# Graph network kernel: one-hot comparisons of sources as 16-bit differences in wide chunks, zeroing in pieces, last two blocks as a pair

## What was changed

- Second layer: ScalarE writes, for each of the five chunks, the difference between the chunk's first node number (per partition) and the source as 16 bits (`srcx`, two slots). VectorE makes all five chunks, each by one `tensor_tensor` `is_equal` of 128x640 against a constant of block offsets (`block_at`). ScalarE's `Square` and `Relu` are gone.
- The four register loads of an addition are moved among the picks, `select1` and `picked` of the step before.
- Between the layers: the zeroing of `big` goes in eight pieces after first-layer steps and four small ones at the end, all on VectorE (before: two on VectorE, one on GpSimd). The last two blocks are finished as a pair: five operations over two blocks, one statistics step, one store of both. `add0(NS-2)` goes ahead of the last message. The general path (not taken by these inputs) keeps block by block.

```diff
-BY_SCALAR = (1, 3)
-BY_VECTOR = (0, 2, 4)
+        block_at = proj[:, 0:CW // 2].bitcast(i16).rearrange("p (b e) -> p b e", b=CB)
+        srcx = [flat[:, 0:CW // 2].bitcast(i16).rearrange("p (c e) -> p c e", c=NC)
+                for flat in (zl[...], selfs[...])]
 # gpsimd
+            nc.gpsimd.iota(block_i, pattern=[[-P, CB], [0, P]], base=0, channel_multiplier=0).then_inc(s_gset, 1)
-            pool.wait_ge(s_l0, 1)
-            pool.wait_ge(s_win, 1)
-            nc.gpsimd.memset(big[:, 0:2 * NP], 0.0).then_inc(s_zrest, 1)
-            pool.wait_ge(s_tab1, 16 * NB)
-            with pool.If(general < 1):
+                pool.wait_ge(s_l0, 1)
+                pool.wait_ge(s_tab1, 16 * (NB - 1))
                 groups(gathers1)
 # scalar
                 if gi > 1:
-                    act.wait_ge(s_xo, (gi - 1) * len(BY_VECTOR))
-                nc.scalar.copy(srch[:, s % 2, :], srcb[:, s % 2, :]).then_inc(s_srch, 1)
-
-            def picks(gi, s):
-                for n, c in enumerate(BY_SCALAR):
...
-                    for j in range(CB):
-                        b = c * CB + j
-                        last = nc.scalar.activation(ohx[:, c % OHS, j, :], srch[:, s % 2, :], ACT.Square, scale=-1.0,
-                                                    bias=node_f[:, b:b + 1])
-                    last.then_inc(s_xs, 1)
-                    act.wait_ge(s_xs, gi * len(BY_SCALAR) + n + 1)
-                    nc.scalar.activation(ohx[:, c % OHS], ohx[:, c % OHS], ACT.Relu, scale=-1.0,
-                                         bias=1.0).then_inc(s_xoa, 1)
+                    act.wait_ge(s_xo, gi * NC - NC)
+                for c in range(NC):
+                    last = nc.scalar.activation(srcx[s % 2][:, c, :], srcb[:, s % 2, :], ACT.Identity, scale=-1.0,
+                                                bias=node_f[:, c * CB:c * CB + 1])
+                last.then_inc(s_srch, 1)
             def relational(gi, s, nth):
                 if exists(gi + 1):
-                    act.wait_ge(s_srch, gi + 2)
                     transposed(gi + 1, s_oep, s_oeT)
-                    picks(gi + 1, (s + 1) % SL)
 # vector
+            DONE = LATE[0] - 1
+            CLEARED = {DENSE_END + 1: (0, NP), DENSE_END + 2: (NP, 2 * NP), DENSE_END + 3: (RINGAT, RHSAT),
+                       DENSE_END + 4: (RHSAT, DSOAT), NS - 5: (DSOAT, MISC), NS - 4: (HWAT, HWAT + DONE * ROW0),
+                       NS - 3: (AGG, AGG - AGG_LO + DONE * P), NS - 2: (PLANE, PLANE + DONE * P)}
+            LAST_CLEARED = ((AGG - AGG_LO + DONE * P, PLANE), (PLANE + DONE * P, HWAT), (HWAT + DONE * ROW0, RINGAT),
+                            (MISC, B * NP))
+            def clear(lo, hi):
+                nc.vector.memset(big[:, lo:hi], 0.0).then_inc(s_zero, 1)
+            def late_outputs():
+                late = slice(LATE[0], NB)
...
+                nc.vector.tensor_tensor(out=rows4, in0=hw4[:, late], in1=pself[:, late, :].unsqueeze(3).to_broadcast([P, 2, H, HF]),
+                                        op=ALU.mult).then_inc(s_vm, 1)
...
+                statistics(IN_LOOP + NC, LATE[0], 2, 0)
+                scales(IN_LOOP + 2, slice(0, 2))
                 for t in range(NS):
+                    if t == NS - 1:
+                        add0(t - 1)
                     message0(t)
...
-                    if t == NS - 2:
-                        nc.vector.memset(big[:, RINGAT:B * NP], 0.0).then_inc(s_zero, 1)
+                    if t in CLEARED:
+                        clear(*CLEARED[t])
                 add0(NS - 1)
+                late_outputs()
+                types1(0)
+                places1(0)
+                for lo, hi in LAST_CLEARED:
+                    clear(lo, hi)
+                nc.vector.memset(mark[:, 0:1], 0.0).then_inc(s_l0, 1)
-            for p in LATE:
-                output_b(p)
-                scales_b(p)
...
-                    for j in range(CB):
-                        b = c * CB + j
-                        last = nc.vector.tensor_scalar(out=ohx[:, c % OHS, j, :], in0=srch[:, s % 2, :],
-                                                       scalar1=node_f[:, b:b + 1], scalar2=None, op0=ALU.is_equal)
-                    last.then_inc(s_xo, 1)
+                    nc.vector.tensor_tensor(out=ohx[:, c % OHS],
+                                            in0=srcx[s % 2][:, c, :].unsqueeze(1).to_broadcast([P, CB, P]),
+                                            in1=block_at, op=ALU.is_equal).then_inc(s_xo, 1)
...
             def relational(gi, s, nth):
                 after = (s + 1) % SL
                 if exists(gi + 1):
                     types1(gi + 1)
-                    picks(gi + 1, after, BY_VECTOR[:1])
+                    picks(gi + 1, after, range(1))
                     places1(gi + 1)
-                    picks(gi + 1, after, BY_VECTOR[1:2])
+                    picks(gi + 1, after, range(1, OHS))
                 if gi:
-                    add1(gi - 1, (s - 1) % SL)
+                    n1[0].append(window1(gi - 1, 3))
+                    add1(gi - 1, (s - 1) % SL, n1[0])
+                n1[0] = []
                 if exists(gi + 1):
-                    picks(gi + 1, after, BY_VECTOR[2:])
+                    picks(gi + 1, after, range(OHS, NC))
+                    n1[0].append(window1(gi, 0))
                     select1(gi + 1, 1 - s % 2)
+                    n1[0].append(window1(gi, 1))
+                    n1[0].append(window1(gi, 2))
                     picked(gi + 1, after)
-            nc.vector.memset(big[:, 2 * NP:RINGAT], 0.0).then_inc(s_zero, 1)
             dve.wait_ge(s_hl, NB + 1)
-            dve.wait_ge(s_zero, 2)
-            dve.wait_ge(s_zrest, 1)
 # tensor
-                    if c in BY_SCALAR:
-                        pe.wait_ge(s_xoa, gi * len(BY_SCALAR) + BY_SCALAR.index(c) + 1)
-                    else:
-                        pe.wait_ge(s_xo, gi * len(BY_VECTOR) + BY_VECTOR.index(c) + 1)
+                    pe.wait_ge(s_xo, gi * NC + c + 1)
```

More of the change, by code:

```diff
@@ L222, in build @@
         w_sb = sb("w_sb", [P, D])
-        wT = sb("wT", [P, D])
         vdiag = w_sb[:].rearrange("p (s k q h) -> p s k q h", s=2, k=2, q=4)
         att_c = sb("att_c", [P, 2])
-        att_m = sb("att_m", [P, 2 * H])
-        wcat = sb("wcat", [P, PW])
-        w_sc = sb("w_sc", [P, 32 + H])
+        proj = sb("proj", [P, D + PW + 32 + H + 2 * H])
+        wT = proj[:, 0:D]
+        wcat = proj[:, D:D + PW]
+        w_sc = proj[:, D + PW:D + PW + 32 + H]
+        att_m = proj[:, D + PW + 32 + H:D + PW + 32 + H + 2 * H]
+        block_at = proj[:, 0:CW // 2].bitcast(i16).rearrange("p (b e) -> p b e", b=CB)
         comp4 = sb("comp4", [P, B])
@@ L306, in build @@
         coef = sb("coef", [P, G, B])
-        pself = sb("pself", [P, NB, H])
-        aself = sb("aself", [P, NB, H])
+        selfs = sb("selfs", [P, 2, NB, H])
+        pself, aself = selfs[:, 0, :, :], selfs[:, 1, :, :]
         zl = sb("zl", [P, NB, 2 * H])
         lo_f = zl[:, :, :].rearrange("p b h -> p (b h)")[:, 0:XT]
-        srch = zl[:, :, :].rearrange("p b h -> p (b h)")[:, 0:P].bitcast(i16).rearrange("p (s e) -> p s e", s=2)
+        srcx = [flat[:, 0:CW // 2].bitcast(i16).rearrange("p (c e) -> p c e", c=NC)
+                for flat in (zl[:, :, :].rearrange("p b h -> p (b h)"), selfs[:, :, :, :].rearrange("p k b h -> p (k b h)"))]
         ps = ctx.enter_context(nc.psum_tensor("ps", [P, 8 * 512], f32))
@@ L551, in _ @@
                         store_b(START.index(t - 1), True)
-                for p in LATE:
-                    store_b(p, True)
+                sp.wait_ge(s_hc, NB + NC)
+                sp.dma_start(table1[LATE[0] * P:NP, :].rearrange("(b p) f -> p b f", p=P),
+                             h1T[:, LATE[0] * P:NP].rearrange("p (b f) -> p b f", b=2)).then_inc(s_tab1, 16)
             with sp.If(general > 0):
@@ L896, in _ @@
             with act.If(general < 1):
-                load_root().then_inc(s_win, 1)
+                root(IN_LOOP + NC + 1, slice(0, 2))
+                act.wait_ge(s_nmr, IN_LOOP + 3)
+                for k, n in enumerate(LATE):
+                    nc.scalar.activation(h1T[:, n * P:n * P + P], xs[:, n * P:n * P + P], ACT.Relu, bias=nmr[:, k:k + 1],
+                                         scale=rinv[:, k:k + 1]).then_inc(s_hc, 1)
                 for p in LATE:
-                    root_b(p)
-                    normalise_b(p, True)
                     turned_b(p, True)
                     looped_b(p)
-                act.wait_ge(s_tab1, 16 * NB)
+                act.wait_ge(s_tab1, 16 * (NB - 1))
                 act.wait_ge(s_h1p, NB)
@@ L1164, in output_b, with types1, places1 @@
                 statistics(p + NC, n, 1, 0)
+            def types1(gi):
+                nc.vector.tensor_tensor(
+                    out=ohe, in0=typ_f[:, gi * G:gi * G + G].unsqueeze(2).to_broadcast([P, G, R]),
```

(89 more changed lines are left out.)

77 lines of the change are left out of this document (34 added, 43 removed).

## The computation

```python
h = relu(layernorm(x));  hw = (h @ W).reshape(n, 8, 16)
e = leaky_relu(a_src[src] + a_dst[dst], 0.2)
alpha = exp(e - max_over_dst(e)); alpha = alpha / segment_sum(alpha, dst)
x = x + segment_sum(hw[src] * alpha, dst) + bias0
h = relu(layernorm(x))
agg = segment_sum(h[src] * edge_weight, edge_type * n + dst)   # 32 relations
x = x + relu(sum_r agg[r] @ W_rel[r] + h_bias + h @ loop_weight)
```

## Where the time went without the edit

| | |
|---|---|
| time before, median of 3 | 1786.75 us (1786.35 to 1789.9) |
| the profiled execution, its own time | 1788.28 us |
| its span in the trace | 1786.5 us |
| PE / PEld busy | 1335.7 us (75%) / 798.7 us (45%) |
| DVE (VectorE) busy | 1314.7 us (74%) |
| ACT (ScalarE) busy | 780.7 us (44%) |
| POOL (GpSimd) busy | 1247.2 us (70%) |
| granted TensorE clock, 900 to 1700 us | 1.00 |
| chain that ended last | ACT L881 16%, PE L1707 10%, PE L1721 10%, ACT L885 8% of the span |

### Profiler output for the unedited kernel

One profiled execution on the slowest core, in us unless ns is written; L12 is line 12 of the kernel. 1 busy time (PEld: TensorE's weight loads), 2 busy tenths in 40 slices (PEclk: granted clock), 3 DMA queues, 4 the chain that ended last, 5 costly groups with the idle time before them and its releaser, 6 DMA issues.

```text
span 1786.5 us, 30273 instructions
## 1 busy us (share of the span) xinstructions
PE 1335.7 (75%) x8222; PEld 798.7 (45%) x8222; DVE 1314.7 (74%) x4059; ACT 780.7 (44%) x2180; POOL 1247.2 (70%) x1277
## 2 busy tenths in 40 slices
PE   4276778778788888543777777788777787777876
PEld 3123233333333323422555555555555565555655
DVE  7578898999897988456676666666666666666664
ACT  3378333333211212213555555555555545555453
POOL 3377777777777777756777776777767777777761
PEclk8668888988887999555999999999999999999999
DMA  3322332333333333321222222222222222222220
GB/s 104 77 68 68 71 74 72 74 74 72 72 75 72 73 76 74 74 52 41 58 61 60 58 58 61 61 61 59 59 60 61 60 58 59 61 60 60 58 58 18
DMA packets 117580, 115.04 MB, mean 64 GB/s; under 512 B 53531, under 2 KB 96027, under 8 KB 117404
## 3 DMA queue, kind: packets, MB, share of 16 engines
q0 software_dynamic: 40192, 86.90, 19.9%
q1 hardware_dynamic: 76780, 26.07, 5.8%
q10 hardware_dynamic: 432, 0.07, 0.0%
HBM read 107.68 MB, written 5.22 MB: 63 GB/s over the span
## 4 chain that ended last, share of the span: by engine, by line
ACT 26%; PE 24%; issue 1%; DVE 1%; DVEq 0%; ACTq 0%; DMA 0%; SPq 0%
ACT work L881 16%; PE ps L1707 10%; PE ps L1721 10%; ACT work L885 8%; PE ps L1731 2%; ACT ohT L750 2%; PE ps L1685 1%; DVEq L1349 0%; DVE work L1336 0%; DVE big L1356 0%; DVE keep L1416 0%; DVE ps L1408 0%; ACTq L749 0%; DVE work L1408 0%; DMA out<-work 0%
## 5 line engine op out<-in xcount | busy, mean ns | idle before, releaser
L650 POOL DMA_INDIRECT work<-table,src_i x706 | 672.0, 952 | 260.3 <-issue 189.5
L641 POOL DMA_INDIRECT work<-table,src_i x550 | 554.7, 1008 | 211.9 <-issue 167.4
L1707 PE MATMUL ps<-keep,work 128*128 128x384 bf16 x2525 | 464.3, 328 | 189.8 <-ACT work L885 179.0
L1707 PEld LDWEIGHTS ps<-keep,work 128*128 128x128 bf16 x2525 | 225.5, 98 | 381.3 <-ACT work L885 228.7
L1581 PE MATMUL ps<-big 128*17 128x512 f32 x800 | 283.5, 676 | 65.3 <-DVE big L1138 60.8
L881 ACT ACTIVATE work<-zl,node_f 128x128 bf16<-128x128 int16 x1010 | 315.2, 389 | 0.7 <-PE ps L1707 0.4
L1336 DVE TENSOR_SCALAR work<-zl,node_f 128x128 bf16<-128x128 int16 x1515 | 285.0, 278 | 33.3 <-PE ps L1707 33.3
L1138 DVE SCALAR_TENSOR_TENSOR big<-ps,big 128x512 f32<-128x512 f32 x400 | 272.3, 739 | 2.6 <-PE ps L1569 1.1
L1356 DVE TENSOR_TENSOR big<-big,ps 128x128 f32 x404 | 116.5, 288 | 202.1 <-issue 158.3
L750 ACT COPY ohT<-ps 128x256 f32<-128x256 f32 x101 | 37.6, 372 | 416.4 <-PE ps L1685 416.4
L1721 PE MATMUL ps<-work 128*128 128x128 f32 x1616 | 196.7, 275 | 0.0
(11 more groups left out here) (181 smaller groups left out, 1410.9 us busy)
## 6 DMA issues: line engine op xcount, KB each, us to landing
work<-table,src_i POOLq DMA_INDIRECT x1256, 2.5
dstb<-dst_r SPq DMA_DIRECT2D x138, 64.0 KB
w_sb<-vtab SPq DMA_DIRECT2D x552, 1.0 KB
dstb<-src_r SPq DMA_DIRECT2D x101, 64.0 KB, 3.0
table<-big SPq DMA_DIRECT2D x5, 360.0 KB, 3.8
table<-keep SPq DMA_DIRECT2D x25, 64.0 KB
out<-work SPq DMA_DIRECT2D x25, 64.0 KB, 1.6
big<-dst_t SPq DMA_DIRECT2D x2, 404.0 KB
```

Source lines behind the costliest of these rows:

```text
L641: nc.gpsimd.indirect_dma_start(out=g0[:, gi % SL, t, :], out_offset=None, in_=table0, in_offset=bass.IndirectOffsetOnAxis(ap=src_i[:, tile ...
L650: nc.gpsimd.indirect_dma_start(out=g1[:, s, t, :], out_offset=None, in_=table1, in_offset=bass.IndirectOffsetOnAxis(ap=src_i[:, gi * G + t ...
L1707: last = mm(cols((6 + s % 2) * 512, 3 * D), ohx[:, c % OHS, j, :], split[:, b].rearrange("p k c -> p (k c)"), start=(b == 0), stop=(b == N ...
```

## On the chip

Faster: a run takes 2.8% less time than it did.

The changed kernel takes 1738.31 us (median of 4 runs, 1736.75 to 1741.61) against 1788.33 us for the kernel before, timed beside it: a ratio of 0.972, 95% interval 0.9698 to 0.9743. The span of its profiled execution is 1734.9 us, 51.6 us less than the 1786.5 us before.

A forecast was written before the change was run, and what follows sets the result against it. It took ScalarE's chain to bound the old loop and GpSimd's gathers the new one. From 1786.75 us it took 45 (loop), 12.5 (between the layers) and some 6 (end), giving about 1723 us, range 1703 to 1757.

The forecast's parts named there:

- 45 us forecast in the loop: Second layer's loop: GpSimd sets the pace at 8.75 to 8.9 us a group against 9.3, winning 45 of 70.8 us.
- 6 us at the end: End of the kernel: it follows the gathers more closely, some 6 us less.
- 12.5 us between the layers: Between the layers: zeroing in pieces frees 8.5 us and the paired finish some 4 us.
- The main cause: Second layer's loop: waits run through ScalarE, 4.6 us a group ahead of PE's last chunk; without them GpSimd sets the pace.
- The price of a wide comparison: VectorE in the second layer: a 128x640 comparison of 16-bit data takes about 0.42 us, five 2.1 us a group.
- The pace of GpSimd: Second layer: 706 gathers busy 672.0 us plus 189.5 us of issue, 861.5 us in all; 8.75 to 8.9 us a group.
- 8.5 for the zeroing: Between the layers: the 8.47 us zeroing stands ahead of the last sparse group's message; doing it in pieces frees 8.5 us.
- 4 for the pair: Between the layers: finishing the last two blocks as a pair frees some 4 us.
- the 7.6 us zeroing: Between the layers: the second zeroing holds the split, not the gathers, so it counts little once GpSimd sets the pace.
- The rival: Second layer: wide comparisons at the 32-bit price make VectorE need 9.8 us a group, kernel about 1825 us; slower, chance 0.05.
- the 32-bit price: VectorE in the second layer: a 640-wide comparison with 32-bit operands takes 823 ns; five cost 3.8 us or more.

## Review

### Why the prediction was right in direction and range, and 15 us too low

The prediction said 1723 us, 1703 to 1757; the kernel took 1738.3 us, from 1788.3 before. The 50 us came because ScalarE's share of the one-hot chunks had set the pace of the second layer, and without it GpSimd's gathers do, 9.0 us a group. The cause was forecast; most terms of the sum were mis-sized, and partly against each other: 45 us forecast in the loop were 22.5, 6 us at the end were 21.7, 12.5 us between the layers were 7.4. That the time fell inside the range owes something to this.

**The main cause, right.** It said that the old loop ran at the pace of ScalarE's `Square` and `Relu` on the way to PE's last chunks, and that without them GpSimd's gathers would set the pace. With one of seven gathers a group left out the kernel before stayed at 1788.2 us, and the changed one fell from 1738.3 to 1614.5 us. PE's wait for ScalarE's last step (179.0 us before) is gone, and PE waits 113.0 us for gathered rows. With all chunks made by VectorE as 25 narrow comparisons a group, in place of five wide ones, the kernel took 1730.0 us: what counts is not the wide form but that ScalarE's steps are gone. The loop's change alone took 1748.7 us, 41 us less than the kernel before; the part between the layers alone, with the old loop, took 1774.3 us.

**The price of a wide comparison, nearly right.** The prediction took 0.42 us for five blocks of 16-bit data; the trace shows 490 ns from start to end and 235.5 us for 505 of them, 0.47 us each. Read with an innermost step of 0, the same operation took 819 ns. The Trainium skill, VectorE: DVE Perf Modes, section "What auto-detection actually checks", asks for 16-bit tensors with a step of one for the faster mode; the two runs agree.

**The pace of GpSimd, mis-sized, in two ways.** The prediction took 861.5 us for 706 gathers, 672.0 busy and 189.5 us of issue, and from it 8.75 to 8.9 us a group. But the 189.5 us were only the gaps that no wait for a slot had covered. Back to back, each gather is followed by 0.30 us, 214.9 us in all in the changed kernel. And the mean gather grew from 952 to 978 ns, 18.6 us over all. Together 690.6 + 214.9 = 905.5 us from first to last, or 9.0 us a group. Before, it was 928.0 us, with 66.4 us of waiting for slots, the buffers of the gathered rows; of these, 25.4 went to issue that the waits had hidden and 18.6 to longer gathers. The term "45 us won in the loop" was in fact 22.5 us.

**Why a gather is longer.** The prediction asked what the new work costs VectorE and not what it does to GpSimd. The length of a gather goes with what VectorE runs: 978 ns with the wide comparison at 490 ns, 1051 ns with it at 819 ns, 966 ns with narrow ones of one SBUF input. Each time the span followed the sum of the gathers: 51.2 us more and 48.8 us longer in the second case, 8.9 us less and 7.5 us shorter in the third. The timeline of the changed kernel shows single cases:

```profile
1403.96 0.94 POOL L651 DMA_INDIRECT work<-table,src_i  x1 [0.30 <-issue]
...
1404.11 0.89 DVE L1362 TENSOR_TENSOR work<-zl,proj 128x640 bf16<-128x640 int16 x2
...
1413.96 0.49 DVE L1362 TENSOR_TENSOR work<-selfs,proj 128x640 bf16<-128x640 int16 x1
...
1414.04 1.23 POOL L651 DMA_INDIRECT work<-table,src_i  x1 [0.30 <-issue]
```

A gather that starts 0.15 us ahead of the comparison takes its usual 0.94 us; one that starts 0.08 us after its start takes 1.23 us, 0.29 us more. It is so throughout. In this trace 145 gathers start inside a wide comparison with at least 0.18 us of it to go, and at least 0.05 us after its start. All 145 are longer than 0.944 us, each by what was left of the comparison less 0.127 us (0.123 to 0.131). Gathers that start inside a wide comparison take 18 us more than 0.944 us each, of 24 us for all 706.

It is not VectorE's being busy that counts. The multiplication that forms `sel1` has one operand in SBUF and one in PSUM and takes 1.22 us; of 65 gathers that start inside it in the same way, none is longer by more than 0.003 us. One of them:

```profile
1027.40 1.22 DVE L1347 TENSOR_TENSOR work<-oh,ps 128x1024 f32<-128x1024 f32 x1 [0.23 <-issue]
1027.65 0.94 POOL L651 DMA_INDIRECT work<-table,src_i  x1 [0.30 <-issue]
```

The Trainium skill, SBUF — State Buffer, section "SBUF: two separate sides", tells of a port pair shared by VectorE and GpSimd as an exclusive lock, held by whichever starts first: by VectorE in a two-port mode, or with two SBUF inputs against a GpSimd operation that reads SBUF. The gathers read their row numbers (`src_i`) from SBUF, and the trace agrees: two SBUF inputs held every such gather, an operand in PSUM none. Two inputs are not the only case: with narrow comparisons of one SBUF input, 39 of 98 gathers that started inside one were held, up to 0.61 us, which is part of why the mean was 966 ns and not less. No row shows in which mode an operation ran, and the lock itself is not seen.

**The end behind the last gather, mis-sized the other way.** The prediction gave 6 us for it; it fell by 21.7 us, from 38.3 to 16.6 us. Before, gathers ran ahead of the slower engines, and when they ended PE had the products of three groups still to begin; now it has one, which makes 18.5 us. This and the pace of GpSimd are two views of one thing: the loop and its tail gave 44 us, where 51 were forecast. The other 3.2 us lie behind the last addition, and the part of the change that bears on them was left out of the prediction: the finishing of the last two blocks now stands inside a branch and not behind it. The gap between the last addition and the product that waits for it was 3.9 us in the kernel before and 4.1 us with the loop's change alone; it is under 0.1 us in the changed kernel and with the part between the layers alone, which both have the move. A wait dropped with it was not tried apart.

**Between the layers, mis-sized.** The forecast was 12.5 us, 8.5 for the zeroing and 4 for the pair; the first gather came 7.4 us earlier. The last message of the first layer began at 796.6 instead of 800.6 us, 4.0 us earlier and not 8.5: two pieces of the zeroing (1.66 and 2.40 us) still stand in the last two steps, and the addition of the step before (0.95 us) now stands ahead of the message. From there to the first gather it was 16.2 instead of 19.5 us, 3.4 us less; but 1.2 us of this is that same addition, gone from this stretch, so the pair gave 2.2 us where 4 were forecast. The 4.0 us hold to 1 or 2 us: in five executions of kernels that do the same up to there the last message began four times at 795.7 to 797.4 us and once at 801.7 us. Right was that the 7.6 us zeroing, which holds the split, would no longer count: with it and the rest of the old part between the layers put back, the loop started 14.8 us later and the last gather came 8.6 us later, as the first had (9.0 us).

**The rival, right that the gain hangs on the price, wrong in the size and in how.** It said that at the 32-bit price VectorE would need 9.8 us a group, and the kernel 1825 us. At 819 ns the kernel took 1785.5 us, with the gain nearly all gone but no slower than before. VectorE was 77 to 83% busy and did not set the pace, GpSimd waited for no slot, and the load of VectorE had been overestimated. The gathers had grown to 1051 ns.

What stays open: the earlier register loads were not tried alone. VectorE made up 1% of the chain that ended last in the kernel before, and in the new loop it is about 66% busy and waits for PE, so they have little to gain at either pace; that is argued from the traces, not shown.

### What to carry to other kernels

When work leaves one engine, look for the next one that has no slack, and take its floor from instructions back to back (here 1.25 us, 0.95 and 0.30), not from totals in which waits hide part of the issue. Then ask what the moved work does to that engine: five 128x640 comparisons a group with two SBUF inputs lengthened the gathers of GpSimd from 952 to 978 ns, and 25 narrow ones, with 69 us more VectorE time, gave a faster kernel (1730.0 us) than five wide ones (1738.3 us). A trial that leaves out one unit of the suspected engine's work, with the old and the new kernel, tells in two runs who sets the pace.

### What the runs showed of the hardware

- An indirect gather of 128 rows costs GpSimd 0.94 us and 0.30 us of issue at best. Its mean grew to 1051 ns with what VectorE ran beside it.
- A gather that starts while VectorE runs an operation with two SBUF inputs is held: 145 of 145 such cases at the wide comparisons of the changed kernel, each longer by the rest of the comparison less 0.127 us. With one of the two operands in PSUM, 0 of 65 were held.
- TensorE's granted clock in the loop fell from 1.00 (2.4 GHz throughout) to 0.93 to 0.97 as a mean of 100 us (first window of the changed kernel below), with PE busier than before but waiting up to 3.0 us at a time for gathered rows; with six gathers a group it was 1.00. The lower mean is made of short stretches at 1.2 GHz: the second window is all at 0.50, and PE had waited 3.02 us for rows ahead of it. The same 16 products took 2.02 us in one group and 3.65 us in another. It cost nothing while GpSimd set the pace; the last group's products, on the way to the end, took 3.58 us. (Each line below: the stretch, its length, busy us and count of PE, PEld, DVE, ACT and POOL, the granted clock, DMA share and GB/s.)

```profile
900.00:1000.00 100.00, 84.04 (x558) 63.84 (x556) 65.05 (x157) 19.28 (x63) 76.52 (x78) 0.93 0.23 60
...
1720.70:1723.90 3.20, 3.20 (x16) 3.02 (x15) 0.00 (x0) 0.00 (x0) 0.00 (x0) 0.50 0.00 0
```
